# Two transformer-like layers over 2048 tokens: five chunks of 256, 512, 512, 512 and 256 tokens, unrolled, in place of four of 512 in a loop

### What does this kernel compute?

```python
x = L0_attn_x                                   # (1, 2048, 128) f32
xn = layernorm(x)
x = x + windowed_attention(xn) + moe64(xn)      # 16 heads, window 64, plus 32 global keys
xn = layernorm(x)                               # moe64: all 64 experts of width 64, weighted by a
x = x + mamba(xn) + moe16(xn)                   # top-6 mask, and a shared one; moe16: 16 experts

def selective_scan(u, dt, Bm, Cm, A, Dp):       # twice, di = 256 channels, 16 states
    def step(h, inp):                           # over the 2048 tokens, in order
        dt_t, B_t, C_t, u_t = inp
        h = exp(dt_t[..., None] * A) * h + dt_t[..., None] * B_t[:, None, :] * u_t[..., None]
        return h, einsum('bds,bs->bd', h, C_t)
    ...
def mamba(x):                                   # per layer: in_proj, causal conv of 4 taps, silu,
    for layer in range(2):                      # x_proj, softplus(dt_proj), scan, gate, out_proj,
        residual = x; x = mlp(mamba_block(x)); x = rmsnorm(x + residual)
    return rmsnorm(x + residual2)
```

### Which lines change?

`SIZES` gives every chunk a length of its own. Every instruction works on the first N(c) columns or T(c) tiles of the same buffers, and waits count what the chunks before did in fact. The `Fori` loops of all engines become Python loops, so that the program has each chunk's instructions once and all wait values are constants. Each step's weight in the merge is scaled with its chunk's length. There is one chunk more, so every step whose count does not go by tiles (16 scans a layer and half, 32 pairs of experts and their load of 6.3 MB, and so on) is issued five times in place of four.

```diff
-CHUNKS = SEQ // CHUNK
 TILES = CHUNK // P
+SIZES = (256, 512, 512, 512, 256)
+CHUNKS = len(SIZES)
...
+def N(c):
+    return SIZES[c]
...
+def T(c):
+    return SIZES[c] // P
...
-        return c * self.per + (k + 1)
+        return sum(self.per(i) for i in range(c)) + (k + 1)
...
-        def steps(names, k=0, scale=1.0):
-            return [(name, k, scale * COST[name]) for name in names.split()]
...
+        def steps(c, names, k=0, scale=1.0):
+            return [(name, c, k, scale * COST[name] * N(c) / CHUNK) for name in names.split()]
...
+        def merged(c):
+            now, following = router(c), start0(c + 1)
+            beside = now[:2] + following[:4] + now[2:4] + following[4:6] + now[4:6] + following[6:7] + now[6:] + following[7:]
+            tokens = end0(c) + beside + ffn_steps(c) + layer0(c + 1)
+            return merge(tokens, length(end0(c)), states(c))
...
-            with fori(0, CHUNKS - 1) as c:
-                following = c + 1
-                for _, name, k, ahead in merged:
-                    go(name, following if ahead else c, k)
-            for _, name, k, _ in last_chunk:
-                go(name, CHUNKS - 1, k)
+            for chunk in range(CHUNKS - 1):
+                for _, name, c, k in merged(chunk):
+                    go(name, c, k)
+            for _, name, c, k in last_chunk(CHUNKS - 1):
+                go(name, c, k)
...
                 for j in range(HALVES):
-                    last = dve.tensor_tensor_scan(hs[:, i % 3, j, :], dA[:, i % 2, j, :], dBu[:, i % 2, j, :],
+                    last = dve.tensor_tensor_scan(hs[:, i % 3, j, 0:N(c)], dA[:, i % 2, j, 0:N(c)], dBu[:, i % 2, j, 0:N(c)],
                                                   state[:, l, j, s:s + 1], ALU.mult, ALU.add)
```

More of the change, by code:

```diff
@@ L60, with before, first_tile, __init__ @@
 ATT = HPG + 1
+def N(c):
+    return SIZES[c]
+def T(c):
+    return SIZES[c] // P
+def before(c):
+    return CHUNK if c == 0 else SIZES[c - 1]
+def first_tile(c):
+    return sum(SIZES[:c]) // P
 class Signal:
-    def __init__(self, sem, per):
-        self.sem, self.per = sem, per
+    def __init__(self, sem, fixed, tiled):
+        self.sem, self.fixed, self.tiled = sem, fixed, tiled
+    def per(self, c):
+        return self.fixed + self.tiled * T(c)
     def at(self, c, k):
-        return c * self.per + (k + 1)
+        return sum(self.per(i) for i in range(c)) + (k + 1)
 def build(nc, t, out):
@@ L80, in build, with signal @@
         signals = []
-        def signal(name, per=1):
-            signals.append(Signal(ctx.enter_context(nc.semaphore(name)), per))
+        def signal(name, per=1, tiled=0):
+            signals.append(Signal(ctx.enter_context(nc.semaphore(name)), per, tiled))
             return signals[-1]
         def once(name):
-            return Signal(ctx.enter_context(nc.semaphore(name)), 0)
+            return Signal(ctx.enter_context(nc.semaphore(name)), 0, 0)
         loads = []
@@ L279, in build, with tiles_of, tab_of, row @@
         m1_ps, m1_ok, m2_ps, m2_ok = signal("m1_ps", L), signal("m1_ok", L), signal("m2_ps", L), signal("m2_ok", L)
-        v_tok_ps, rms_v, rms_sq, rms_sd = signal("v_tok_ps", L), signal("rms_v", 7 * 3), signal("rms_sq", 3), signal("rms_sd", 3)
+        v_tok_ps, rms_v, rms_sq, rms_sd = signal("v_tok_ps", L), signal("rms_v", 3 * 3, 3), signal("rms_sq", 3), signal("rms_sd", 3)
         xlT_ps, xlT_ok, ff_ps, fin_v = signal("xlT_ps"), signal("xlT_ok"), signal("ff_ps"), signal("fin_v", 2)
-        x_dram = t["x"].rearrange("(c n p) d -> p c n d", p=P, n=TILES)
-        out_dram = out.rearrange("(c n p) d -> p c n d", p=P, n=TILES)
+        def tiles_of(rows, c):
+            return rows.rearrange("(n p) d -> p n d", p=P)[:, first_tile(c):first_tile(c) + T(c), :]
+        def tab_of(c):
+            return t["tab"][:, :, first_tile(c) * P:first_tile(c) * P + N(c)]
         e_dram = t["experts"].rearrange("(n q) p w f -> p n q w f", q=PER)
-        tab_dram = t["tab"].rearrange("c p k n -> p c k n")
-        def steps(names, k=0, scale=1.0):
-            return [(name, k, scale * COST[name]) for name in names.split()]
-        def row(name, count):
-            return [(name, n, COST[name]) for n in range(count)]
-        norm = "ln_var ln_std ln_norm ln_turn ln_T"
[L298 to L307, removed]
+        def steps(c, names, k=0, scale=1.0):
+            return [(name, c, k, scale * COST[name] * N(c) / CHUNK) for name in names.split()]
+        def row(c, name, count):
+            return [(name, c, n, COST[name] * N(c) / CHUNK) for n in range(count)]
+        norm = "ln_var ln_std ln_norm ln_turn ln_T"
         rms = "rms_sum rms_squares rms_std rms_out"
@@ L310, in build, with end0, router @@
         end_m = "y_end y_copy y_turn y_gate m_out m_outT m_w1 m_gelu1 m_w2 m_gelu2 v_turn " + rms
-        states = steps(start_m, 0, FIRST) + row("scan", DS + 1) + steps(end_m, 0, MIDDLE)
-        states += steps("m_turn m_T " + start_m, 1, MIDDLE) + [(name, DS + 1 + n, w) for name, n, w in row("scan", DS + 1)]
-        states += steps(end_m, 1, LAST) + steps(rms + " final", LAYERS, LAST)
+        def end0(c):
+            return steps(c, "res_T x1") + steps(c, norm, 1)
+        def router(c):
+            return steps(c, "fr_logit fr_softmax") + row(c, "fr_gate", 4) + steps(c, "fr_turn fr_T")
@@ new lines, in ffn_steps, with start0, layer0 @@
+        def ffn_steps(c):
+            return row(c, "ffn", E1) + steps(c, "ffn_out")
+        def start0(c):
+            return steps(c, norm) + row(c, "qk", 2 * GROUPS) + row(c, "v", 2)
+        def layer0(c):
+            scores = row(c, "att", ATT * T(c) + 3)
+            tops = row(c, "rt_top", 5)
+            out = steps(c, "rt_logit")
+            for n, step in enumerate(scores):
+                out.append(step)
+                if n % 3 == 2 and tops:
+                    out.append(tops.pop(0))
+            return out + tops + steps(c, "o_turn moe o_T o_out rt_turn rt_T") + row(c, "moe", M)[1:]
@@ L315, in length, with states @@
+        def states(c):
+            out = steps(c, start_m, 0, FIRST) + row(c, "scan", DS + 1) + steps(c, end_m, 0, MIDDLE)
+            out += steps(c, "m_turn m_T " + start_m, 1, MIDDLE) + [(name, c, DS + 1 + n, w) for name, c, n, w in row(c, "scan", DS + 1)]
+            return out + steps(c, end_m, 1, LAST) + steps(c, rms + " final", LAYERS, LAST)
         def length(steps):
-            return sum(step[2] for step in steps)
-        def merge(tokens, stretch):
+            return sum(step[3] for step in steps)
@@ L320, in timed, with merge @@
+        def merge(tokens, after, others, stretch=None):
             def timed(steps, done, rate):
-                for name, k, w, *ahead in steps:
-                    yield done + rate * w / 2, name, k, ahead == [1]
+                for name, c, k, w in steps:
+                    yield done + rate * w / 2, name, c, k
                     done += rate * w
-            return sorted(list(timed(tokens, 0, 1)) + list(timed(states, length(end0), stretch)))
-        def of_next(steps):
-            return [(*step, 1) for step in steps]
@@ L329, in build @@
[L329 to L333, removed]
-        seen = [(name, 0) for name in ("g_stat", "g_std", "g_norm", "g_turn", "g_T", "g_kv", "g_rot")]
-        first_chunk = start0[:3]
@@ L338, in build @@
-        for n, step in enumerate(start0[3:]):
-            first_chunk += [step] + seen[n:n + 1]
-        first_chunk += layer0 + [("decay", 0)]
+            stretch = stretch or BALANCE * (length(tokens) - after) / length(others)
+            return sorted(list(timed(tokens, 0, 1)) + list(timed(others, after, stretch)))
+        def merged(c):
[3 more added lines that the diff above has]
+            return merge(tokens, length(end0(c)), states(c))
@@ new lines, in last_chunk, with first_chunk @@
+        def last_chunk(c):
+            return merge(end0(c) + router(c) + ffn_steps(c), length(end0(c)), states(c), 1)
+        seen = [(name, 0) for name in ("g_stat", "g_std", "g_norm", "g_turn", "g_T", "g_kv", "g_rot")]
+        def first_chunk():
+            steps = start0(0)
+            out = steps[:3]
+            for n, step in enumerate(steps[3:]):
+                out += [step] + [(name, 0, k, 0) for name, k in seen[n:n + 1]]
+            return out + layer0(0) + [("decay", 0, 0, 0)]
@@ L342, in qk_bank, with run_chunks @@
         def qk_bank(c, p):
-            return 2 * (p % 2) if isinstance(c, int) else 2
-        def run_chunks(fori, engine):
+            return 2 if c else 2 * (p % 2)
+        def run_chunks(engine):
             def go(name, c, k):
@@ L385, in _ @@
                 experts(0, n)
-            with sp.Fori(0, CHUNKS - 1) as c:
+            for c in range(CHUNKS - 1):
                 sp.wait_ge(qk_rot.sem, qk_rot.at(c, 16))
-                sp.dma_start(tab[:, :, :], tab_dram[:, c + 1]).then_inc(tab_in.sem, 16)
```

(44 more changed lines are left out.)

382 lines of the change are left out of this document (191 added, 191 removed).

### Where does the old version spend its time?

One profiled execution on the slowest core, in us unless ns is written; L12 is line 12 of the kernel. 1 busy time (PEld: TensorE's weight loads), 2 busy tenths in 40 slices (PEclk: granted clock), 3 DMA queues, 4 the chain that ended last, 5 costly groups with the idle time before them and its releaser, 6 DMA issues.

```text
span 1791.4 us, 19171 instructions
## 1 busy us (share of the span) xinstructions
PE 1313.2 (73%) x5837; PEld 725.8 (41%) x5865; DVE 1303.4 (73%) x2036; ACT 666.7 (37%) x1420; POOL 420.0 (23%) x187
## 2 busy tenths in 40 slices
PE   6999955799677954689867975579867896656354
PEld 3774422357334422347533432245633442232132
DVE  4546769956699759965599766994679966892793
ACT  1322243345443334335444234335544243432432
POOL 2000007600242005720044001750034100540450
PEclk8559977896699976796679997888769998755555
DMA  5002200000001110000001110000001110000000
GB/s 184 1 1 62 63 24 1 24 1 1 1 27 40 58 31 1 24 1 1 1 9 36 44 43 24 1 0 1 1 1 31 40 53 7 0 1 0 1 1 6
DMA packets 29067, 37.81 MB, mean 21 GB/s; under 512 B 5568, under 2 KB 27616, under 8 KB 28320
## 3 DMA queue, kind: packets, MB, share of 16 engines
q1 hardware_dynamic: 26848, 35.46, 6.6%
q10 hardware_dynamic: 2112, 1.05, 0.2%
HBM read 35.45 MB, written 1.05 MB: 20 GB/s over the span
## 4 chain that ended last, share of the span: by engine, by line
PE 41%; DVE 24%; issue 17%; POOL 10%; ACT 5%; DVEq 1%; POOLq 0%; ACTq 0%
DVE hs L1342 10%; POOL dBu L1481 7%; PE pa L474 4%; PE pa L572 4%; PE pa L404 4%; PE pa L557 3%; PE pa L574 3%; PE pa L607 3%; DVE rot L1175 2%; PE pa L502 2%; DVE rot L1184 2%; PE pm L635 2%; PE pm L662 2%; POOL kT L1453 1%; PE pm L642 1%
## 5 line engine op out<-in xcount | busy, mean ns | idle before, releaser
L1342 DVE TENSOR_TENSOR_SCAN hs<-dA,state,dBu 128x512 f32<-128x512 f32 x256 | 400.7, 1606 | 24.2 <-POOL dBu L1481 14.3
L1481 POOL TENSOR_TENSOR dBu<-du,b_row 128x1024 f32<-128x1024 f32 x128 | 333.2, 2603 | 250.2 <-ACT b_row L742 181.7
L691 PE MATMUL pm<-bc_p,w_sel_bc 96*128 96x512 bf16 x256 | 114.1, 462 | 269.0 <-DVE hs L1352 201.8
L742 ACT ACTIVATE b_row<-pm 128x512 f32<-128x512 f32 x128 | 76.2, 595 | 301.6 <-PE pm L691 253.5
L904 ACT ACTIVATE dA<-dt,w_a_neg 128x512 f32<-128x512 f32 x256 | 170.1, 713 | 46.7 <-DVE hs L1342 44.9
L691 PEld LDWEIGHTS pm<-bc_p,w_sel_bc 96*128 96x128 bf16 x256 | 27.9, 109 | 381.1 <-DVE hs L1352 270.6
L830 ACT ACTIVATE rot<-pa 128x512 f32<-128x512 f32 x132 | 78.8, 597 | 273.2 <-PE pa L572 264.2
L662 PE MATMUL pm<-w_ident,hs 128*128 128x128 f32 x1024 | 169.8, 322 | 0.0
L1352 DVE TENSOR_TENSOR hs<-hs,pm 128x1024 f32<-128x1024 f32 x128 | 156.4, 1222 | 5.8 <-PE pm L691 1.4
L662 PEld LDWEIGHTS pm<-w_ident,hs 128*128 128x128 f32 x1024 | 152.4, 169 | 20.1 <-issue 11.2
L1175 DVE SCALAR_TENSOR_TENSOR rot<-rot,pa 128x512 f32<-128x512 f32 x132 | 90.3, 684 | 79.9 <-ACT rot L830 79.7
(11 more groups left out here) (254 smaller groups left out, 2040.2 us busy)
## 6 DMA issues: line engine op xcount, KB each, us to landing
ring<-in_experts SPq DMA_DIRECT2D x128, 192.0 KB, 2.3
tab<-in_tab SPq DMA_DIRECT2D x4, 1024.0 KB, 4.8
xin<-in_x SPq DMA_DIRECT2D x4, 256.0 KB, 2.8
w_expert_w<-in_expert_w SPq DMA_DIRECT2D x1, 1024.0 KB, 7.0
out_y<-fin ACTq DMA_DIRECT2D x4, 256.0 KB, 3.1
w_wq<-in_wq SPq DMA_DIRECT2D x1, 512.0 KB, 3.8
w_wk<-in_wk SPq DMA_DIRECT2D x1, 512.0 KB, 4.5
w_sel_moe<-in_sel_moe SPq DMA_DIRECT2D x1, 512.0 KB, 6.0
```

What stands on the lines that cost most here:

```text
L691: pe.matmul(pm[:, bank, :], sel_bc[:, row:row + 1].to_broadcast([n, P]), bc_p[:, :], start=True, stop=True)\
L1342: last = dve.tensor_tensor_scan(hs[:, i % 3, j, :], dA[:, i % 2, j, :], dBu[:, i % 2, j, :], state[:, l, j, s:s + 1], ALU.mult, ALU.add)
L1481: alone(dbu_ok, c, i + 1, pool.tensor_tensor(dBu[:, i % 2, :, :], du[:, :, :], b_row[:, i % 2, :].unsqueeze(1).to_broadcast([P, HALVES, CH ...
```

### How fast was the old version?

| | |
|---|---|
| time, median of 3 runs | 1776.07 us (1775.43 to 1781.14) |
| time of the profiled execution | 1793.26 us, span 1791.4 us |
| TensorE matmul (PE) busy | 1313.2 us, 73% |
| VectorE (DVE) busy | 1303.4 us, 73% |
| ScalarE (ACT) busy | 666.7 us, 37% |
| GpSimd (POOL) busy | 420.0 us, 23% |
| mean granted TensorE clock | 0.791 of full speed |
| chain that ended last | PE 41%, DVE 24%, issue 17%, POOL 10%, ACT 5% |

### Did it help?

The kernel now needs 5.1% more time.

The changed kernel takes 1866.16 us (1863.81 to 1874.5, 4 runs) against 1775.75 us, a ratio of 1.0506 with a 95% interval of 1.0468 to 1.0544: some 90 us slower, where 24 had been forecast and 1832 us was the top of the range. The profiled execution of the kernel before was a slow one (1793.26 us against a median of 1776), with one merged stretch, from 638 to 1065 us, some 8 us longer than the others.

What follows compares the result with a forecast made beforehand. Two interleaved chains of waits were taken to bound full merged stretches at 419 us, about 77% of DVE. Ends gain 228 us, half-width stretches cost 257, some 5 returns: 1776 + 24 gives 1800 us, range 1768 to 1832.

Steps and rivals of the forecast that it cites:

- The ends halve, 228 us gained: First stretch (chunk 0's attention and first experts) 218 to 125 us, last (final chunk's state-space layers) 316 to 181: 228 gained.
- The two half-width stretches take 316 and 360 us, together 257 more than the one they replace: Merged stretches with half the states (316 us) or half the tokens (360) total 676, replacing one of 419: 257 us cost.
- The check by DVE: Half-width merged stretches from DVE's busy time at 77%: 120 + 108 us plus fixed costs gives 309; 216 + 60 gives 358.
- the fixed part of some 500 DVE and 1450 PE instructions: The net loss of 29 us was called mostly this fixed part, from one more chunk.
- Waits without register arithmetic and a denser PE return 5 us: Constant waits and denser PE work (granted clock 0.62 in the last stretch, 0.81 to 0.85 merged) may return some 5 us.
- The forecast's terms made 29: Gain of 228 us at the ends against 257 us cost in the merged stretches: net 29 us lost.
- The rival of the prediction: Half-width merged stretches hide one chain in the other, 295 and 335 us; total about 1754 us; chance of faster 0.20.

### Why was the prediction wrong?

**The main cause.** A fifth chunk repeats everything that does not shrink with its width. Against the same unrolled program with four chunks of 512, DVE's busy time rose by 61 us (1306.4 to 1367.5, for 364 more instructions, 168 ns each) and the span by 80 (1782.0 to 1862.0). That time added to DVE is paid in full was shown alone: with every scan cut in two at the same elements (the second half starts from the chunk's old state, so part of the recurrence is left out), DVE was 84.4 us busier and the program 83.3 us longer. The remaining 19 us are more idle time of DVE. The cost grows with the number of chunks in the main, not with their being unlike: eight chunks of 256, all alike, took 2164.78 us, and chunks of 512, 512, 512, 256 and 256, with one stretch of unlike widths fewer, took 1892.33.

**"The ends halve, 228 us gained": nearly.** Cut one full period ahead of the first `final` (the last step of a chunk) in both traces, the first stretch fell from 220 to 125 us (forecast: 218 to 125). The last fell from 303 to 182 (forecast: 316 to 181), taken from the last `final` but one to the last. The forecast cut the trace before into three equal stretches of 419 us; its `final` steps stand at 637.8, 1065.4 and 1484.8 us, so the forecast's last window had begun some 10 us too early. Gain 216, so 12 us were promised too much. The two lengths of 125 and 181 us were right in part by luck: the 181 came from a stretch taken too long with a fixed part put too small (23 us above a half, where 31 were measured), and the 125 were given loading alone as their reason, while some 7 of the 15 us above a half are the expert pairs' (32 pairs at 0.23 us, below).

**"The two half-width stretches take 316 and 360 us, together 257 more than the one they replace": the step that failed.** They took 329.5 and 384, together 294 more. The forecast took the midpoint between a full stretch and one with a side missing altogether. Such a midpoint charges half of the missing side's fixed part, where a half-width chunk charges all of it. The check by DVE repeated this: it put half a load of tokens at 60 us, half of 120, and the trace of eight chunks of 256 has 73 us for it (72.82 in the first stretch). (216 + 73) / 0.77 would have been 375, close to the 384. This step held 37 us of the error. The forecast also called the loss the fixed part of some 500 DVE and 1450 PE instructions; those are the counts of a whole stretch, where the change added 364 DVE instructions and 440 matmul records to the unrolled program of four chunks, the others going by tiles.

**"Waits without register arithmetic and a denser PE return 5 us": wrong.** Unrolled alone the kernel took 1783.28 us against 1779.53 (ratio 1.0015, 0.9992 to 1.0038), and the granted clock in full stretches stayed at 0.81 to 0.84. The mean granted clock did not rise: it was 0.783 to 0.795 in ten executions unrolled, 0.795 to 0.808 in thirteen with the loop, and 0.776 to 0.785 in four of the changed kernel. The changed kernel's full stretches kept 419 us, 3 us more in sum than in the unrolled program of four chunks. The Trainium skill, "Runtime: NRT & Kernel Launch", section "Instruction fetch mechanics", says that a taken branch whose target is not in the fetched window breaks the sequential prefetch, and that this is one reason to unroll. Between the loop of three passes and the unrolled program no such cost could be measured here (the ratio of 1.0015 above).

**The sum.** -95 (first) + 294 (half-width stretches) + 3 (full ones) - 121 (last) = 81 us, which is the 81 us between the two traces' last `final` (1777.9 and 1858.9 us). The forecast's terms made 29, so 52 us are the terms': 37 in the half-width stretches, 12 at the ends, 3 in the full ones. Of the other 14 us between the 24 forecast and the 90 measured, 5 are the return that did not come and 2 the spread between single profiled executions and medians (1866.16 and 1783.28 us lie 83 apart). The last 7 lie between the unrolled program of four chunks (1783.28) and the median of the kernel before that the result is compared with (1775.75), and measured side by side those two kernels did not differ.

**The rival of the prediction**, that the half-width stretches hide one chain in the other and take 295 and 335 us, did not come about. A stretch is not one mixture of two chains: it alternates between windows that DVE fills (57.65 of 60 us among the scans) and windows that PE nearly fills (54.32 of 60 in the attention). The likely reason is that the merged order is fixed, so that work saved or added in one of them does not move into the idle time of the other; no run changed the order.

**What DVE's fixed part is.** The medians of a scan, 1276 ns at 512 columns and 743 at 256, leave 210 ns that do not depend on the width. That is no price: in a row and without POOL beside them four scans of 256 take 2.68 us and two of 512 take 2.46, so 0.11 us for each added one, and over the whole run an added one cost 0.33 us (84.4 us by 256), since many stand beside POOL's products. The medians of the product behind the scan, 1222 ns at 1024 and 689 at 512, leave 156. The Trainium skill, "VectorE: DVE Perf Modes", section on the TRN2 errata, gives an f32 tensor_tensor add (N + 151) cycles at 0.96 GHz, so 157 ns that no width removes; the trace agrees for this product, with 156.

**PE's part is of another kind.** With every expert product of 512 columns made as two of 256, 738 more matmul records left PE's busy time at 1319.1 us (1318.9 unsplit). The Trainium skill, in the same section, says that this errata does not affect TensorE, and that run fits it. Yet an expert pair alone took 2.79 us at 512 columns and 1.63 at 256, though half is 1.40. At half width a ring of three engines sets the pace: DVE's product (0.42 us) frees the accumulator for PE's gate product (0.70), which ACT's activation (0.38) and DVE's next product wait for, 1.63 us with 0.13 between the steps. At 512 columns the ring's steps take 0.69, 1.02 and 0.60 us, and PE's own 2.79 us cover them. The Trainium skill, "TensorE: Matmul & The Clock Gate", on why back-to-back is faster, says that the drain of one product overlaps the fill of the next in a stream, and that an isolated one cannot hide it. The two kernels agree: 256-column products in an unbroken pair cost nothing more, and where each is waited for a pair costs 0.23 us more.

**What stays open.** The two unlike stretches take 714 us, a full and a half one that are alike take 682 (419.5 + 262.6). So 31 us may be due to the unlike widths, to the order of steps that the merge gives there, or in part to the clock: the stretch of 384 us was granted 0.75 where full ones have 0.82, and among the stretches of eight chunks of 256 those granted 0.74 took 266 and 267 us, the others, at 0.78 to 0.79, 262 or 263. They are no proof of the former: with chunks of 384, 384, 512, 384 and 384, the stretches of 384 beside 512 and 512 beside 384 took 779 us, hardly more than a full one and one of 384 beside 384 (419 + 358), and the latter is itself 17 us above the mean of the 512 and 256 ones. No run varied the order with the widths held. Nor was it tried which hand-offs make up the 19 us of idle time, or how the 61 us of DVE's busy time divide into bare fixed parts and what POOL's work beside them adds.

### What carries over to other kernels?

Shortening the first and last stage of a software pipeline by cutting smaller chunks pays only if the time gained at the ends exceeds the fixed part of the chunks added; here the ends gave 216 us and cost 297 in the middle. Count the instructions per chunk that do not go by its width, price them by a run that adds only such instructions (here 168 ns each on DVE with a fifth chunk, 330 for scans beside POOL), and charge that in full where the engine is the one that fills the window, however idle it is on average. The difference of two median durations missed this (54 us expected for the split scans, 84 measured). Look also for rings of short steps between engines: they halve less than the work does, and at half the width one of them can take over the pace. Never interpolate a half-width stage towards one in which the work is absent.

### What did the runs show of the hardware that was not expected?

- Cutting each f32 product of 512 columns in two left PE's busy time at 1319.1 us (1318.9 unsplit), with 738 more matmul records and 149 us more of weight loads. The mean busy times had suggested 139 ns for each added product. Record lengths of 592 ns at 512 columns and 379 at 256 leave 166 ns that do not go by the width, and in a stream they overlap. A difference of record lengths is no price on TensorE.
- An added 256-column scan cost 330 ns of DVE (84.4 us by 256), not the 210 ns of the medians, while POOL's busy time fell from 414.4 to 385.4 us. Single 512-column scans reach 3.4 us against a median of 1.28 in the unrolled kernel. The added cost lies where both engines work: in a row, four scans of 256 in place of two of 512 took 0.22 us more with POOL idle, and 2.27 more (5.68 against 3.41) with two POOL products beside them, which themselves took 4.2 us in place of 5.3. The two engines lengthen each other's instructions there; how this is shared out was not isolated.
